# A graph network's steps from its second norm to its last table as one pipelined stage, and six VectorE operations of the last layer in pieces

### What is the reference?

```python
x = _layernorm(x + L1(x), axis=-1)                     # the first norm of the change
# L2
edge_aggr = zeros((n, 128)).at[row].add(edge_features)
combined = concatenate([x, edge_aggr, global_expand], axis=-1) @ W_c + b_c
h = softplus(combined @ W1 + b1)
h = softplus(h @ W2 + b2)
x = _layernorm(x + h @ W3 + b3, axis=-1)               # the second
# L3
h = (x @ W).reshape(N, 4, 32)                          # the last table, with the scores of each node
e = leaky_relu(a_i . h[row] + a_j . h[col])            # per edge and head
# keep the 8 largest e of each row and head, softmax over them, sum alpha * h[col], elu
```

### What does the change do?

The norm, the multilayer perceptron, the second norm and the node table become one stage, `stage_tail`. It works in 13 chunks of up to four blocks (512 columns); in each of 25 turns PE, ScalarE and VectorE handle different chunks. ScalarE takes most copies out of PSUM, the squares of the norms and the absolute value in softplus; PE transposes straight from X and `acc`. GpSimd's stores of first scores move into this stage, each after its chunk's scores are there. In the last layer six operations of VectorE over 128 x 6656 elements become eight pieces of 832 columns each. Left out of the diff: the old bodies, the loads of the weights, the helpers of the norms and four of the six operations in pieces.

```diff
-    s_first, s_start, s_raw = v.pool_dma_sem("z_first"), v.pool_dma_sem("z_start"), sem("z_raw")
+    s_start, s_raw = v.pool_dma_sem("z_start"), sem("z_raw")
...
-                for b in range(NB):
-                    nc.gpsimd.indirect_dma_start(
-                        out=v.firsts[:, :], out_offset=bass.IndirectOffsetOnAxis(ap=v.base[:, b:b + 1], axis=0),
-                        in_=v.scores[:, b, H:2 * H], in_offset=None).then_inc(s_first, 16)
...
-                act.wait_ge(s_first, 16 * NB)
+                act.wait_ge(v.s_firsts, 16 * NB)
...
-                nc.vector.tensor_tensor(VV, VV, seg.behind[:, :, :], ALU.add).then_inc(s_e, 1)
+
+                bits = [(h, slice(a, z)) for h in range(H) for a, z in seg.cuts]
+                for h, c in bits:
+                    last = nc.vector.tensor_tensor(VV[:, h, c], VV[:, h, c], seg.behind[:, h, c], ALU.add)
+                last.then_inc(s_e, 1)
                 dve.wait_ge(s_e, 1)
-                nc.vector.scalar_tensor_tensor(VV, VV, 0.2, VV, ALU.mult, ALU.max).then_inc(s_e, 1)
+                for h, c in bits:
+                    last = nc.vector.scalar_tensor_tensor(VV[:, h, c], VV[:, h, c], 0.2, VV[:, h, c], ALU.mult, ALU.max)
+                last.then_inc(s_e, 1)
                 dve.wait_ge(s_e, 2)
...
-def stage_mlp(nc, v, aggr):
...
+def stage_tail(nc, v, acc):
+
+
+
+    CB, LAG = 4, 4
+    NCH = -(-NBX // CB)
+    H = 4
+    size = lambda c: min(c * CB + CB, NBX) - c * CB
+    nodes = lambda a, z: slice(a * CB, min(z * CB, NBX))
+
+    norm1, norm2 = ((0, 3), (3, 7), (7, NCH)), ((0, 4), (4, 8), (8, 11), (11, NCH))
+    ends2 = {z - 1 + LAG: n for n, (_, z) in enumerate(norm2)}
+    turn3, t = {}, 0
+    for a, z in norm2:
+        for c in range(a, z):
+            t = max(t + 1, z - 1 + LAG + 3)
+            turn3[t] = c
+    turns = t + 3
+    number, seen = {}, 0
+    for i in range(turns):
+        if i < NCH:
+            number["x", i], seen = seen, seen + 1
+        if i in turn3:
+            number["y", turn3[i]], seen = seen, seen + 1
+
...
+                for c in range(NCH):
+                    sp.wait_ge(s_row, c + 1)
+                    sp.dma_start(table[:, c * CB:c * CB + size(c), :], row[:, c % 3, 0:size(c), :]).then_inc(s_st[c % 3], 16)
+                for u in range(3):
+                    sp.wait_ge(s_st[u], 16 * ((NCH - u + 2) // 3))
+
+            @block.gpsimd
+            def _(pool):
+                for b in range(NB):
+                    pool.wait_ge(s_sc, b // CB + 1)
+                    nc.gpsimd.indirect_dma_start(
+                        out=v.firsts[:, :], out_offset=bass.IndirectOffsetOnAxis(ap=v.base[:, b:b + 1], axis=0),
+                        in_=v.scores[:, b, H:2 * H], in_offset=None).then_inc(v.s_firsts, 16)
 
             @block.tensor
             def _(pe):
-                pe.wait_ge(s_w, 16 * 11)
-                nc.tensor.matmul(psg[:, 0:1], wt["wg"][:, :], gf[:, :], start=True, stop=True).then_inc(s_z, 1)
+                for c in range(NCH):
+                    if c >= 2:
+                        pe.wait_ge(s_ac, c - 1)
+                    for j in range(size(c)):
+                        last = nc.tensor.transpose(ps_t[c % 2][:, j * P:(j + 1) * P], acc[:, c * CB + j, C + 1:2 * C + 1],
+                                                   v.ident[:, :])
+                    last.then_inc(s_at, 1)
+                pe.wait_ge(s_w, 16 * (10 + CB))
+                nc.tensor.matmul(ps_o[:, 0:1], wt["wg"][:, :], gf[:, :], start=True, stop=True).then_inc(s_g, 1)
+                pe.wait_ge(s_cc, 1)
+                pe.wait_ge(s_ac, NCH)
+
+                def turn(n, b, blocks):
+                    if n >= 2:
+                        pe.wait_ge(s_xt, n - 1)
+                    for j in range(blocks):
+                        last = nc.tensor.transpose(ps_t[n % 2][:, j * P:(j + 1) * P], v.X[:, b + j, :], v.ident[:, :])
+                    last.then_inc(s_tr, 1)
+
+                def combined(c):
+                    n = size(c) * P
+                    if c:
+                        pe.wait_ge(s_c0, c)
+                    nc.tensor.matmul(ps_0[:, 0:n], wt["wa"][:, :], at[:, c * CB * P:c * CB * P + n], start=True, stop=False)
+                    pe.wait_ge(s_xt, number["x", c] + 1)
+                    nc.tensor.matmul(ps_0[:, 0:n], wt["wx"][:, :], xt[:, c % 2, 0:n], start=False, stop=True).then_inc(s_z0, 1)
+
+                def hidden1(c):
+                    n = size(c) * P
+                    if c:
+                        pe.wait_ge(s_max[0], c)
+                    pe.wait_ge(s_c0, c + 1)
+                    nc.tensor.matmul(ps_1[:, 0:n], wt["m1"][:, :], c0[:, c % 2, 0:n], start=True, stop=True).then_inc(s_z[0], 1)
+
+                def hidden2(c):
+                    n = size(c) * P
+                    if c:
+                        pe.wait_ge(s_max[1], c)
+                    pe.wait_ge(s_h[0], c + 1)
+                    nc.tensor.matmul(ps_2[:, 0:n], wt["m2"][:, :], hh[:, 0, c % 2, 0:n], start=True, stop=True).then_inc(s_z[1], 1)
+
+                def outputs(c):
+                    n = size(c) * P
+                    if c:
+                        pe.wait_ge(s_sum, c)
+                    nc.tensor.matmul(ps_o[:, 0:n], v.ones[0:1, :], flat(b3[:, 0:size(c), :]), start=True, stop=False)
+                    pe.wait_ge(s_h[1], c + 1)
+                    for j in range(size(c)):
+                        last = nc.tensor.matmul(ps_o[:, j * P:(j + 1) * P], hh[:, 1, c % 2, j * P:(j + 1) * P],
+                                                wt["m3"][:, :], start=False, stop=(j == size(c) - 1))
+                    last.then_inc(s_mo, 1)
+
+                def rows(c):
+                    if c:
+                        pe.wait_ge(s_row, c)
+                    pe.wait_ge(s_xt, number["y", c] + 1)
+                    for j in range(size(c)):
+                        last = nc.tensor.matmul(ps_r[:, j // 2, j % 2 * W:(j % 2 + 1) * W], x3[:, c % 2, j * P:(j + 1) * P],
+                                                v.tables[2].rhs[:, 0:W], start=True, stop=True)
+                    last.then_inc(s_rw, 1)
+
+                for i in range(turns):
+                    if 0 <= i - LAG < NCH:
+                        outputs(i - LAG)
+                    if 0 <= i - 3 < NCH:
+                        hidden2(i - 3)
+                    if 0 <= i - 2 < NCH:
+                        hidden1(i - 2)
+                    if 0 <= i - 1 < NCH:
+                        combined(i - 1)
+                    if i < NCH:
+                        pe.wait_ge(s_x1, 1 + sum(i >= z for _, z in norm1))
+                        turn(number["x", i], i * CB, size(i))
+                    if i - 1 in turn3:
+                        rows(turn3[i - 1])
+                    if i in turn3:
+                        c = turn3[i]
+                        pe.wait_ge(s_x2, 1 + sum(c >= z for _, z in norm2))
+                        turn(number["y", c], c * CB, size(c))
+
...
+                def softplus(n, c):
+                    k = size(c) * P
+                    z, bias = (ps_1, ps_2)[n], (b1, b2)[n]
+                    t = tt[:, n, c % 2, 0:k]
+                    if c >= 2:
+                        act.wait_ge(s_h[n], c - 1)
+                    act.wait_ge(s_z[n], c + 1)
+                    nc.scalar.activation(t, z[:, 0:k], ACT.Abs, bias=bias[:, 0:1]).then_inc(s_abs[n], 1)
+                    act.wait_ge(s_abs[n], c + 1)
+                    nc.scalar.activation(t, t, ACT.Exp, scale=-1.0).then_inc(s_exp[n], 1)
+                    act.wait_ge(s_exp[n], c + 1)
+                    nc.scalar.activation(t, t, ACT.Ln, bias=1.0).then_inc(s_log[n], 1)
+
+                for c in range(NCH):
+                    act.wait_ge(s_at, c + 1)
+                    nc.scalar.activation(at[:, c * CB * P:(c * CB + size(c)) * P], ps_t[c % 2][:, 0:size(c) * P],
+                                         ACT.Copy).then_inc(s_ac, 1)
+                square(0, *norm1[0])
+                root(0, *norm1[0])
+                for i in range(turns):
+                    if 0 <= i - 3 < NCH:
+                        softplus(1, i - 3)
+                    if 0 <= i - 2 < NCH:
+                        softplus(0, i - 2)
+                    if 0 <= i - 1 < NCH:
+                        c = i - 1
+                        if c >= 2:
+                            act.wait_ge(s_z[0], c - 1)
+                        act.wait_ge(s_cc, 1)
+                        act.wait_ge(s_z0, c + 1)
+                        nc.scalar.activation(c0[:, c % 2, 0:size(c) * P], ps_0[:, 0:size(c) * P], ACT.Identity,
+                                             bias=cc[:, 0:1]).then_inc(s_c0, 1)
+                    if i < NCH:
+                        if i >= 2:
+                            act.wait_ge(s_z0, i - 1)
+                        act.wait_ge(s_tr, number["x", i] + 1)
```

(221 more changed lines are left out.)

1 line of the change is left out of this document (removed).

### What did one profiled run look like?

How to read it: one execution, slowest core, us unless ns; L and a number is a source line. 1 busy time by engine, 2 the same in 40 slices (tenths; PEclk the granted TensorE clock), 3 DMA queues, 4 the chain that set the end, 5 groups by cost and what they waited for, 6 DMA issues and landing times. The chain is left out here.

```text
span 9613.9 us, 193785 instructions
## 1 busy us (share of the span) xinstructions
PE 6706.1 (70%) x41926; PEld 5578.7 (58%) x41927; DVE 6465.1 (67%) x12225; ACT 1574.5 (16%) x4579; POOL 6425.2 (67%) x7772
## 2 busy tenths in 40 slices
PE   5999999996488287777776269995588800167443
PEld 4788778885377176666666247772377700056333
DVE  3444444444677687777775258887488899999336
ACT  1111111110211144444442001111100000011000
POOL 2777777771288277777777658881077788877772
PEclk9999999999699699999997589996599955599556
DMA  4777777774277176666666799991089932399654
GB/s 119 206 208 209 207 207 207 208 210 128 71 211 210 40 213 208 207 208 209 209 208 211 162 179 270 270 272 33 15 228 259 261 83 73 85 256 253 164 159 115
DMA packets 2114543, 1742.94 MB, mean 181 GB/s; under 512 B 377277, under 2 KB 1838704, under 8 KB 2114272
## 3 DMA queue, kind: packets, MB, share of 16 engines
q1 hardware_dynamic: 1218134, 819.30, 29.2%
q10 hardware_dynamic: 710140, 472.87, 19.8%
q0 software_dynamic: 186160, 449.72, 16.7%
HBM read 1289.62 MB, written 453.29 MB: 181 GB/s over the span
## 5 line engine op out<-in xcount | busy, mean ns | idle before, releaser
L1591 POOL DMA_INDIRECT z_xg<-table,srci x1664 | 1892.3, 1137 | 507.1 <-issue 475.7
L1162 POOL DMA_INDIRECT sorted<-m_rows,srci x1612 | 1608.6, 998 | 532.5 <-issue 439.8
L464 POOL DMA_INDIRECT g_xg<-table,srci x1612 | 1579.8, 980 | 491.1 <-issue 453.4
L1458 PE MATMUL n_ps<-n_row,n_oh 128*128 128x257 f32 x3712 | 883.9, 390 | 214.9 <-DVE n_row L1434 198.1
L483 PE MATMUL g_psg<-g_wg,g_eT 128*128 128x136 f32 x3224 | 1027.9, 475 | 0.0
L1651 PE MATMUL z_ps<-z_wrow,z_oh 128*128 128x132 f32 x3712 | 649.6, 330 | 485.5 <-DVE z_wrow L1815 250.9
L1458 PEld LDWEIGHTS n_ps<-n_row,n_oh 128*128 128x128 f32 x3712 | 678.4, 190 | 420.3 <-issue 339.8
L1651 PEld LDWEIGHTS z_ps<-z_wrow,z_oh 128*128 128x128 f32 x3712 | 559.8, 229 | 575.3 <-issue 544.9
L500 PE MATMUL g_psx<-scores,g_hot 128*128 x3608 | 835.8, 362 | 71.0 <-DVE e_score L591 69.1
L483 PEld LDWEIGHTS g_psg<-g_wg,g_eT 128*128 128x128 f32 x3224 | 769.5, 324 | 190.9 <-issue 190.9
L500 PEld LDWEIGHTS g_psx<-scores,g_hot 128*128 128x128 f32 x3608 | 807.1, 329 | 86.2 <-issue 85.0
(11 more groups left out here) (400 smaller groups left out, 12951.2 us busy)
## 6 DMA issues: line engine op xcount, KB each, us to landing
n_row<-sorted SPq DMA_DIRECT2D x464, 520.0 KB, 4.4
z_buf<-gathered ACTq DMA_DIRECT2D x464, 256.0 KB, 3.6
g_keys<-dst_row ACTq DMA_DIRECT2D x451, 256.0 KB
ag_buf<-gated SPq DMA_DIRECT2D x451, 256.0 KB, 3.3
m_keys<-dst_row ACTq DMA_DIRECT2D x451, 256.0 KB
gathered<-z_xg SPq DMA_DIRECT2D x416, 256.0 KB
gated<-g_y SPq DMA_DIRECT2D x403, 256.0 KB
g_eT<-in_attr_t SPq DMA_DIRECT2D x402, 256.0 KB
```

What stands on the lines that cost most here:

```text
L464: nc.gpsimd.indirect_dma_start(out=xg[:, u, j, :], out_offset=None, in_=v.table[:, :], in_offset=bass.IndirectOffsetOnAxis(ap=v.srci[:, t: ...
L1162: nc.gpsimd.indirect_dma_start(out=v.sorted[:, :], out_offset=bass.IndirectOffsetOnAxis(ap=place[:, t:t + 1], axis=0), in_=rows[:, u, j, : ...
L1458: last = nc.tensor.matmul(ps[u % 4][:, 0:ROW], oh[:, u, j, :], row[:, u, j, 0:ROW], start=(j == 0), stop=(j == G - 1))
L1591: nc.gpsimd.indirect_dma_start(out=xg[:, u, j, :], out_offset=None, in_=v.table[:, :], in_offset=bass.IndirectOffsetOnAxis(ap=v.dsti[:, t: ...
```

### What were the times without the change?

| | |
|---|---|
| time, median of 3 runs | 9617.4 us (9613.44 to 9618.92) |
| profiled execution | 9615.68 us |
| its span | 9613.9 us |
| PE busy | 6706.1 us (70%) |
| VectorE (DVE) busy | 6465.1 us (67%) |
| ScalarE (ACT) busy | 1574.5 us (16%) |
| GpSimd (POOL) busy | 6425.2 us (67%) |
| gathers of the last layer, L1591, x1664 | 1892.3 us busy, 1137 ns each, 507.1 us idle before |

### What was expected?

The prediction took GpSimd's gathers to bound the kernel around and behind the change. It summed 205 us from the pipelined stage and 50 us from moving the stores to 255 us, forecasting 9362 us, between 9300 and 9425.

### Did it help?

Faster: a run takes 3.0% less time than it did.

The changed kernel takes 9327.64 us (9322.99 to 9336.64, 4 runs), the kernel before on the same chips 9618.16 us: a ratio of 0.9699, 95% interval 0.9682 to 0.9716, 290.5 us less. The profiled execution has a span of 9328.0 us.

What follows compares the result with a forecast made beforehand.

Steps and rivals of the forecast that it cites:

- GpSimd's gathers set the end: Last layer: 1664 gathers bound the kernel; in the last stretch GpSimd is busy 450 of 690 us, VectorE only 320.
- The stage's length: Ahead of the last layer: six serial stages, 424.6 us, become one pipeline of 25 turns taking 220, removing 205 us.
- the predicted bound: New pipelined stage: 185 us at PE's high clock, the lower end of the predicted length; 248 at the low clock.
- The bare start: Stage start: PE's 50 transposes at 469 ns each, VectorE waiting, then the first third of norm one; about 38 us.
- the lower of the two prices: Full pipeline turn of PE, 28 blocks of 128 columns: some 7 to 8 us at full clock, against 13 at low.
- The stores of first scores: Head of last layer: 49 stores leave GpSimd's front, worth 73 us, of which some 50 stay.
- the named limit: Last layer: gather group 1 needs look-up 2, so it starts about 30 us in, not 7.
- VectorE's six operations in pieces cost it about 3 us, off the path: Last layer: cutting VectorE's six operations into pieces costs VectorE about 3 us, none of it on the path.
- The first term: Ahead of the last layer: six serial stages become one pipeline, 424.6 us to 220, removing 205 us.
- the second 29 too large: Head of last layer: moving the stores of first scores away keeps some 50 of 73 us.
- The strongest way to the other side: Pipelined stage in lockstep: 25 turns of 19 us and the start take 513 us, kernel 9655 us; chance of slower 0.02.

### Why was the prediction right in its sum and wrong in its terms?

**The main cause.** The one pipelined stage is 247 of the 290.5 us: with it alone, the stores of first scores back in the last layer and VectorE's six operations whole, the kernel took 9368.9 us against 9616.2. The stores' place adds 21 us (9347.7 with both), the pieces another 20 (9327.6 with all three). These add up to 289; the changed kernel and the one before, timed side by side, differ by 290.5. By the traces the stage is 246 us, the stores' place 18, the pieces 20 to 31.

**GpSimd's gathers set the end: right.** In the kernel before no gap between two of the 1,664 gathers is over 0.32 us. There, and in every run, the end came 171.7 to 173.4 us after the last gather was issued, and what was won ahead of the gathers, or among them, was won at the end.

**The stage's length: right in mechanism, mis-sized.** The prediction had the 424.6 us of the six old stages become 220, between 185 at PE's high clock and 248 at the low one. Counted from the same point it took 205 us, and the last 29 of those passed behind the last table row, 22 of them with stores of GpSimd; with the stores moved away the stage took 178, under the predicted bound. So this term was worth 247 us, not 205. Two prices were too high. The bare start was put at 38 us from 50 transposes of 469 ns each; PE did them in 9.41 us, 188 ns each, and began its first turn at 6569.6 us, 23 us into the stage. The 469 ns was the mean duration of one instruction at the low clock (granted 0.50, the level of 1.2 GHz, in that stretch, and 0.83 over the new string), and durations of neighbours overlap: before, 100 of them had 39.8 us of busy time, 398 ns each. And PE's clock was granted at 0.87 in the dense stretch, where PE was busy for 76 of 90 us; before it was 0.56 over the six stages. A full turn then took 8.5 us in the mean of nine (6.9 to 13.1), near the lower of the two prices, 7 to 8 and 13, and the light ones at the close took 2.4 to 4.1 us.

**What made the stage short is shown in part.** Forcing PE to wait in each turn until ScalarE and VectorE were through the last one cost 57 us. The other 190 stand without a run of their own, so how they divide is not shown. In the traces, busy time of the three engines fell from 507 to 357 us with the stage alone (VectorE 238 to 121, PE 214 to 122 at a clock of 0.82 instead of 0.56, ScalarE up from 55 to 114), and they worked 2.0 at a time instead of 1.2. At 1.2 at a time, 357 us of work would last 298 us, so, as an estimate, half of the gain is less busy time (PE's share of it partly by the clock) and half is concurrency, of which the wait took away only that between turns.

**The stores of first scores: the named limit was right, a cost was missed.** The prediction kept 50 of the 73 us that GpSimd's 49 stores took at the head of the last layer, because group 1 of the gathers waits for a look-up. It did: 6.04 us on PE, group 1 at 32.5 us into the layer (30 predicted) instead of 79.2, 47 us won. What it left out is the price on the other side. Toward the close the scores become ready faster than GpSimd issues their stores (1.26 us each, four to a chunk, against a chunk every 2.3 to 3.8 us), so 22 us of stores were left when the last table row was out at 6722 us, and the last layer began 29.0 us behind that row instead of 5.3. With another 3 to 4 us in the stage before that row, whose cause is open, the price is 26 to 28 us. The net is 18 us by the traces and 21 by the measured times, instead of 50.

**"VectorE's six operations in pieces cost it about 3 us, off the path": wrong.** The cost to VectorE was sized well: five of the six took 7.57 us instead of 7.09, the sixth 5.09 instead of 3.64, 3.9 us in all. But the pieces lay on the path, and they gave the gathers 20 to 30 us: the kernel before went from 9616.2 to 9586.4 us with the pieces alone, and the changed kernel was 20 us slower without them (9347.7). The step that failed was to ask what VectorE's operation costs on VectorE alone. A gather beside a 7.09 us operation lasted 6.8 to 7.8 us, beside its pieces of 832 columns 1.56 to 1.76. In nearly the same time of VectorE (676.5 and 680.3 us) 345 gathers started with the six operations whole and 365 with them in pieces. With the 32 operations of the knock-out in the changed kernel made whole as well, exactly 32 gathers took over 5 us and the kernel 102 us more. The Trainium skill, page "SBUF — State Buffer", section "Who interferes with whom", says that a VectorE instruction with two SBUF inputs contends with a GpSimd instruction that reads SBUF, and that a DMA seen stalled by VectorE was issued from GpSimd. By that rule the gathers, which read their indices from SBUF, are held for the whole operation, and the trace agrees: 6.89 and 6.82 us beside 7.09. The same section reports a probe in which such an operation (tensor_tensor) did not stall a DMA; here it stalled these indirect ones, and for them the measurement decides. That the two contend for SBUF is the rule's account; the runs show the stall, and that it goes with the length of the operation.

**The sum.** 205 + 50 was 255 us; measured one by one were 247 + 21 + 20, 289 before rounding. The first term was 42 too small, the second 29 too large, the third missing, so the predicted 9362 us stood 34 us over the measured 9328, which lies in the range of 9300 to 9425. That it came this close is in part luck: the first two misses have opposite signs. The strongest way to the other side, turns in lockstep at 19 us each and 9655 us in all, priced a lockstep far too dearly: with PE made to wait in each turn, two full turns took 14.8 and 14.2 us and the kernel 9384.8 us.

### What carries over to other kernels?

When GpSimd issues the transfers that bound a kernel, look at GpSimd's rows beside each long VectorE operation. If one transfer lasts as long as the operation, cutting the operation into pieces was worth more here than the 0.48 us that it cost; if transfers pass beside it undisturbed, as beside the memset of 5.56 us, there is nothing to win. Work moved from the head of one stage into the one ahead is won only as far as the barrier between the two doesn't wait for it; compare when the work becomes ready with how fast its engine issues it. And price a string of instructions by the length of a whole string (50 in 9.41 us), not by the mean duration of one (304 to 328 ns).

### What did the runs show of the hardware?

- The same gather takes very different times, by what VectorE does beside it: 0.94 us beside the look-ups' reductions and beside a memset of 5.56 us, mostly 1.5 to 1.8 beside operations of 832 columns with two inputs, 3.21 beside scans of 1664 columns (3.6 us), 6.7 to 7.8 beside 6656 columns (7.09 us). Beside an operation with one input it took 3.78 us with the operation whole (3.64 us) and 0.94 beside its eight pieces (5.09 us together). So not VectorE's busy time but the kind and length of each of its operations sets GpSimd's pace there: one gather passed beside 7.09 us of a whole operation, four beside 7.57 us of pieces. As an estimate, 1,664 gathers of 0.94 us would keep GpSimd busy for 1564 us; it was busy for 1892 us before and 1878 after, so some 314 us still lie above that.
- Cutting an operation of 6656 columns into eight cost VectorE 0.48 us where it had two inputs (7.09 to 7.57), and 1.45 us where it had one (3.64 to 5.09).
- Within the new stage two 512-column matmuls took 1.91 us after a wait and 1.02 us later in the same turn; the granted clock over the stage rose from 0.72 in lockstep to 0.78 in the changed kernel and 0.82 with the stage alone, where the closing wait is shorter.
